# Softmax attention: TensorE's program written out without a loop, with the last value product of an image in step 0 of the next

## The edit

TensorE's program calls its body in a Python loop from image -1 to image 16, so that the hardware loop is gone from this engine; the other engines keep theirs. The 33rd pass is gone as well. The four matmuls of the last value product now stand in step 0 of the next image, between its second and its third score, where each other step has the product of the step before. VectorE's move of the last group out of the accumulator goes from the end of an image to step 0 of the next, behind that step's maxima.

```diff
@@ VectorE, body @@
                     if steps and s and s % TILES == 0:
                         out_of(n, s // TILES - 1)
+                    if finish and s == 0:
+                        out_of(n - 1, STEPS // TILES - 1)
                     if (s - 1) % TILES == 0 and (s > 1 and steps or s == 1 and finish):
                         scale_out(*((n, s // TILES - 1) if s > 1 else (n - 1, STEPS // TILES - 1)))
-                if steps:
-                    out_of(n, STEPS // TILES - 1)
@@ TensorE, body @@
-                for s in range(STEPS + 1):
+                for s in range(STEPS):
...
-                    between = [unit + (buffer,) for unit in max_units(n, s)] if s < STEPS else []
+                    between = [unit + (buffer,) for unit in max_units(n, s)]
                     for j in range(GROUP):
-                        if steps and s < STEPS:
+                        if steps:
                             scores(n, s, parity, j)
...
                         if j == 1 and steps and s:
                             products(n, s - 1, parity)
-                    if s == STEPS:
-                        break
+                        if j == 1 and finish and s == 0:
+                            products(n - 1, STEPS - 1, 1 - parity)
...
-            images(pe, body)
+            for n in range(-1, IMAGES + 1):
+                body(n, n % 2)
```

## The program it belongs to

```python
def _L2_attn_ref(x, Wq, Wk, Wv, Wo):
    ...
    q = (x @ Wq).reshape(b, s, N_HEADS, D_K)
    kk = (x @ Wk).reshape(b, s, N_KV, D_K)
    v = (x @ Wv).reshape(b, s, N_KV, D_K)
    q = q.reshape(b, s, N_KV, N_GROUPS, D_K)
    scores = jnp.einsum('bqkgd,btkd->bkgqt', q, kk) * inv_sqrt_dk
    attn = jax.nn.softmax(scores, axis=-1)
    out = jnp.einsum('bkgqt,btkd->bqkgd', attn, v)
    return out.reshape(b, s, D_MODEL) @ Wo
...
t = t + _L2_attn_ref(_ln_t(t), L2_attn_Wq, L2_attn_Wk, L2_attn_Wv, L2_attn_Wo)
```

## Where the time went without the edit

| what | value |
|---|---|
| median of three runs | 4169.49 us (4164.7 to 4171.19) |
| the profiled execution | 4171.62 us, its span 4169.9 us |
| PE, DVE, ACT, POOL busy in the whole span | 80%, 71%, 50%, 41% |
| attention steps, 285 to 2118 us: PE, DVE, ACT busy | 1723.13, 1501.53, 1245.14 of 1833 us |
| granted TensorE clock in that stretch, by image or pair of images | 0.99 to 1.00 |

### Profiler output for the unedited kernel

One profiled execution on the slowest core, in us unless ns is written; L12 is line 12 of the kernel. 1 busy time (PEld: TensorE's weight loads), 2 busy tenths in 40 slices (PEclk: granted clock), 3 DMA queues, 4 the chain that ended last, 5 costly groups with the idle time before them and its releaser, 6 DMA issues. The chain is left out here.

```text
span 4169.9 us, 69037 instructions
## 1 busy us (share of the span) xinstructions
PE 3329.7 (80%) x20395; PEld 1660.4 (40%) x20397; DVE 2956.5 (71%) x6280; ACT 2088.2 (50%) x3690; POOL 1711.9 (41%) x2093
## 2 busy tenths in 40 slices
PE   2579999999999999999938997278877778548883
PEld 0212333333333333333216885155555555435552
DVE  7578888888888888888626664667776667546564
ACT  3326666666666666666726775012211222147671
POOL 2111233233323333333244555236666666337772
PEclk9769999999999999999968998599999999879995
DMA  2021121122220111111013332001111111033336
GB/s 91 22 36 24 28 40 39 39 40 40 41 40 23 29 37 38 38 40 40 12 40 113 105 104 83 10 21 37 39 38 40 37 36 37 25 114 102 98 99 256
DMA packets 122360, 226.28 MB, mean 54 GB/s; under 512 B 36048, under 2 KB 41416, under 8 KB 121880
## 3 DMA queue, kind: packets, MB, share of 16 engines
q1 hardware_dynamic: 82776, 142.33, 13.5%
q0 software_dynamic: 33664, 69.27, 5.2%
q10 hardware_dynamic: 5536, 9.99, 0.6%
HBM read 116.99 MB, written 104.50 MB: 53 GB/s over the span
## 5 line engine op out<-in xcount | busy, mean ns | idle before, releaser
L1229 ACT ACTIVATE b_probs<-b_ps_s 128x512 f32<-128x512 f32 x2048 | 1183.5, 596 | 654.4 <-PE b_ps_s L1273 615.9
L1020 DVE TENSOR_REDUCE b_maxes<-b_ps_m 128x1 f32<-128x1024 f32 x1024 | 1216.4, 1215 | 262.3 <-PE b_ps_m L1261 253.4
L1273 PE MATMUL b_ps_s<-b_qs,b_ks 99*128 99x512 bf16 x2048 | 785.0, 386 | 43.5 <-ACT b_probs L1229 13.6
L1261 PE MATMUL b_ps_m<-b_ks,b_qs 96*128 96x512 bf16 x2048 | 634.8, 392 | 66.5 <-DVE b_maxes L1020 46.9
L1285 PE MATMUL b_ps_o<-b_probs,b_vs 128*32 128x512 f32 x4096 | 545.5, 604 | 23.6 <-ACT b_probs L1229 22.8
L1273 PEld LDWEIGHTS b_ps_s<-b_qs,b_ks 99*128 99x128 bf16 x2048 | 197.9, 97 | 830.0 <-ACT b_probs L1229 683.8
L938 POOL DMA_INDIRECT slots_in<-b_xn,b_slot x256 | 250.9, 980 | 384.0 <-ACT b_probs L1229 336.5
L1905 POOL DMA_INDIRECT pair_rows<-e_y_out,e_xin x284 | 290.9, 1024 | 131.1 <-issue 83.5
L2543 POOL DMA_INDIRECT cards_in<-d_cards,d_slot x256 | 252.8, 988 | 182.2 <-DVE d_slot L2821 95.5
L2475 POOL DMA_INDIRECT d_y<-slots_out,d_slot_now x256 | 246.2, 962 | 136.8 <-issue 63.8
L1261 PEld LDWEIGHTS b_ps_m<-b_ks,b_qs 96*128 96x128 bf16 x2048 | 189.3, 99 | 242.0 <-DVE b_maxes L1020 117.5
(11 more groups left out here) (493 smaller groups left out, 6441.9 us busy)
## 6 DMA issues: line engine op xcount, KB each, us to landing
b_qs<-b_q_parts SPq DMA_DIRECT2D x96, 256.0 KB, 8.1
e_xin<-cards_in SPq DMA_DIRECT2D x71, 260.0 KB, 2.8
c_xin<-slots_in SPq DMA_DIRECT2D x71, 256.0 KB, 2.6
slots_out<-c_y_out SPq DMA_DIRECT2D x71, 256.0 KB, 2.0
f_pairs<-pair_rows SPq DMA_DIRECT2D x32, 512.0 KB, 7.9
b_q_parts<-b_qparts SPq DMA_DIRECT2D x16, 768.0 KB, 3.4
a_x<-in_x_dram SPq DMA_DIRECT2D x8, 1024.0 KB, 11.0
out_dram<-f_turned ACTq DMA_DIRECT2D x16, 512.0 KB, 6.8
```

The lines of the kernel that those rows point to most:

```text
L1020: nc.vector.tensor_reduce(maxes[:, kv, u:u + 1], ps_m[:, u % 2], AX.X, ALU.max).then_inc(m_free, 1)
L1229: nc.scalar.activation(probs[:, s % PROBS, j * HALF:(j + 1) * HALF], ps_s[:, j % 2], ACT.Exp).then_inc(exp_done, 1)
L1261: last = nc.tensor.matmul(ps_m[:, u % 2, half * HALF:(half + 1) * HALF], qs[0:STACK, buffer, h * PX + qt * P:h * PX + qt * P + P], ks[0:ST ...
L1273: nc.tensor.matmul(ps_s[:, j % 2], ks[0:rows, parity, kv * PX + tt * P:kv * PX + tt * P + P], qs[0:rows, parity, h * PX + half * HALF:h * ...
```

## A guess before measuring

TensorE was taken to bound the attention stage. Boundaries (11.4 us) and jumps (22.8 us) gave 34 us, less 6.5 us for ScalarE's jump: net 28 us, predicting 4,142 us, range 4,131 to 4,155.

## On the chip

Run time went down by 0.54%.

The changed kernel takes 4147.51 us (4145.69 to 4149.85, five runs) against 4171.19 us (4164.70 to 4175.76, five runs) for the kernel before beside it: a ratio of 0.9946 with a 95% interval of 0.9935 to 0.9957, or 23.7 us less, with 18 to 27 us inside the interval. The profiled spans are 4143.9 us and 4169.9 us.

A forecast was written before the change was run, and what follows sets the result against it.

The forecast's parts named there:

- straight code fetched too late: Straight code for ten more images on TensorE: one 5.7 us pause in each gives back 57 us, ending at 4,198 us.
- a clock that falls in the wait left at the jumps: At the four jumps, the 1.6 us stall also drops the clock, worth up to 2.5 us each, ending at 4,151 us.
- The step on ordinary boundaries: At 15 image boundaries, covering TensorE's wait for ScalarE's last exponential gains about 0.76 us each, 11.4 us.
- The step on the jumps: At TensorE's four jumps back, product to product falls from 10.12 to 4.43 us, 22.8 us; ScalarE's jump returns 6.5 us.
- ScalarE's own jump: At the four jumps, the next image's third score waits for ScalarE's kept loop; about 1.6 us come back each, 6.5 us.
- VectorE's jump nearly a step of slack: At the four jumps back, VectorE's kept loop has nearly a step of slack, so no cost was counted for it.

## Afterwards

### Why the forecast was near, and where it was wrong

**The main cause of the measured gain is the loop's jump on TensorE.** The kernel fell from 4171.19 to 4147.51 us (ratio 0.9946, 0.9935 to 0.9957), inside the forecast range of 4,131 to 4,155 us around 4,142. Each of the four jumps back had cost a pause of 2.87 to 3.56 us on TensorE in the trace, and behind it a stretch at the lower level of the clock (granted clock 0.50, 1.2 of 2.4 GHz, over the 5 us behind the last of them). From the last exponential of one image to the ninth of the next these four places took 12.88 us each before and 8.81 after, 16.3 us in all. The attention steps as a whole got 15.9 us shorter: 2.5 came at the other boundaries, and 2.8 were lost between the boundaries. With TensorE's loop alone taken away the kernel took 4158.17 us, 9.2 less than the one before, and the attention steps were 10.3 us shorter; with the last product and VectorE's move alone shifted it took 4160.74 us, 6.7 less, and the attention steps were 3.3 us shorter.

**What the jump is.** TensorE's branch record at the loop's end (in the queue PEldq) lasts 3,364 to 4,052 ns at the four jumps back, and 83 ns at the loop's exit. In the view, ns as least, median and most:

```profile
L746 PEldq COMPARE_BRANCH  x5: 83/3492/4052, 849.0 to 1788.4; - x5
```

In each of the four pauses the instruction queue q8 moved a packet of 16 KB: it started 0.9 to 1.0 us behind the branch at three of them, and 1.7 us behind it at the one with the longest record. The Trainium skill, "Runtime: NRT & Kernel Launch", section "Instruction fetch mechanics", says that a taken branch to a place outside the window of instructions at hand must wait until they are fetched. The trace agrees, with some 3,500 ns for the taken branch and 83 for the other. That this fetch makes the pause is read from these records; no run changed the fetch alone. Straight code brought no pauses: from 300 to 2100 us q8 moved 1.46 MB before, in 89 packets, and 1.21 after, and no pause of TensorE for `issue` is left. So the way in which the forecast could have turned into a loss, straight code fetched too late, did not come. Nor did the smaller one, a clock that falls in the wait left at the jumps: at the four places of the changed kernel the granted clock was 1.00.

**The step on ordinary boundaries failed.** The forecast took 0.76 us from each of 15 boundaries, 11.4 us, for a wait of the last product for ScalarE. At the eleven where nothing jumps, 0.22 us each came, 2.5 us in all. The wait for ScalarE did go, but the change also put VectorE's move of the finished group behind both maxima of the next image's step 0, and the next group's first product can't start before that move: it waits 0.51 us there. The forecast counted TensorE's idle time that goes, and didn't ask what the same change delays on VectorE. With the move placed between the two maxima these boundaries fell from 7.30 to 6.71 us each and the stage by another 7.2 us, which shows that this was the cause. From before the change to there it is 0.82 us at each (7.53 to 6.71), so the price of 0.76 was about right.

**The step on the jumps was right in kind, and too large.** The forecast took 34 us for everything on TensorE and gave back 1.6 us at each jump for ScalarE's own jump: 4.8 us net each; 4.07 came. Most of what is missing has two reasons. The forecast priced all four jumps by one that took 10.12 us from the start of one value product to the start of the next; the four took 9.62 us in the mean (8.89 to 10.45), 0.5 us less. And the wait of the last product brought too little here for the same reason as at the ordinary boundaries. What was given back was nearly right in size: the four places took 8.81 us each after the change and 7.35 when ScalarE and VectorE were written out too, 1.5 us less. But ScalarE's jump is not alone in it. The forecast gave VectorE's jump nearly a step of slack, and it has none: VectorE's first maximum behind the jump started 0.2 us after ScalarE's first exponential, and it must finish two maxima and the move before the next product. TensorE waits 1.22 us for ScalarE in the trace and then 0.50 for VectorE's move. With ScalarE alone written out without a loop these places took 8.46 to 8.56 us at three and 10.18 at one, where the granted clock fell to 0.57; with VectorE alone written out they took 8.67 each. Two delays that end together hide each other, and taking away either one gives little.

**The shift earns more at the jumps than at the ordinary boundaries, for which it was counted.** With the loop alone taken away, VectorE still moves the last group before it jumps: its next maximum started 2.46 us after the move, and TensorE waited 1.18 us for it. The shift lets VectorE jump earlier. On top of the loop's removal it gave 0.5 to 0.7 us at three of the jumps, and 2.3 at the fourth, where without it the clock fell; at an ordinary boundary it gave 0.14. At all 15 boundaries together, the loop alone gave 13.1 us, the shift alone 5.6 and both 18.8, so there the two parts add up. Over the whole of the attention steps they seem not to, 10.3 and 3.3 against 15.9, as with the shift alone two images waited 1.7 and 1.9 us for a transfer of keys.

**That the total was so near is partly luck.** The forecast of 28 us was for the attention steps, which gave 15.9: 5.9 us were missing at the ordinary boundaries and 3.0 at the jumps, and 2.8 were lost between the boundaries, which the forecast left out. The other 8 us or so of the measured 23.7 lie elsewhere or in the spread of the runs: in the profiled pair the later attention layer took 5.5 us less on TensorE for the same 7,084 matmuls, at a granted clock of 0.89 instead of 0.88. The change touches nothing there, and why they differ is not shown. Behind the last exponential, where all eight profiled kernels (the one before, the changed one and six variants of them) have the same work, they took 2040.7 to 2053.5 us, the kernel before 2053.2 and the changed one 2044.2; and the runs of the kernel before beside four of the variants spread from 4160 to 4177 us. In the six variants the change in time and in the steps agreed within 3.4 us. The interval's lower end, 18 us, is near what the stage shows.

What stays open: between the boundaries the changed kernel lost 2.8 us of these gains. Of these, 2.1 us lie in the ten images of the loop's range (0.1 to 0.5 us each), and 0.7 in the first image, which took 110.2 to 111.5 us over these eight kernels. With VectorE written out too the time between the boundaries went back to 1702.9 us or below, from 1705.6; which wait carries it was not found.

### What to carry to other kernels

When a loop on the bounding engine is written out, look in the trace for the jumps of the other engines at the same moment: they were hidden under it, and where two of them end together, only removing both pays. When work is shifted to fill a wait, follow what its consumer on another engine is queued behind; here one place earlier in VectorE's program was worth 6.5 us at the ordinary boundaries, where the shift itself had brought 2.5. Read the gain from the stage that the change touches before you credit it with the whole difference: here 16 of 24 us.

### What the runs showed of the hardware that was not expected

With TensorE's loop alone taken away, the clock fell behind one of the four jumps although no pause of TensorE there was longer than 1.10 us: its pauses were 0.69, 0.66 and 1.10 us. The granted clock in the 4 us behind them, as stretch, its length, busy time of PE, PEld, DVE, ACT, POOL, then the clock, the DMA share and GB/s:

```profile
1551.00:1555.00 4.00, 3.67 (x13) 0.70 (x14) 2.60 (x3) 1.09 (x2) 0.95 (x1) 0.57 0.04 16
```

That boundary took 10.93 us instead of 9.43 to 9.59. At another one of the same kernel, with pauses of 0.69, 0.68 and 1.18 us, the clock stayed at 1.00. With ScalarE's program written out on top of the change, the same was seen: the clock was 0.57 over 4 us at one of the four places, behind pauses of 0.68 and 1.02 us, and 1.00 at another, behind pauses of 0.43 and 1.02.

The branch itself is not where the time of a jump shows on ScalarE and VectorE: their records at the loop's end last 45 and 63 ns in the median, and the next instruction of the loop comes 2.4 to 3.2 us behind the branch at the fourth jump, before and after the change. The Trainium skill, "Advanced Engine Details and Errata", section "Control Flow Timing", gives about 108 ns for a compare-and-branch; that order of size is what the records show where the branch is not taken (83 ns on TensorE), and the 3,364 to 4,052 ns of the taken one are far from it.
